# The band mask of the window scores: added by VectorE in PSUM in place of two identity matmuls per tile

### Which function is being tuned?

```python
def attn(x, w_qkv, w_out, b_out):                 # HEADS = 8, KS = 4, ST = 2
    qkv = x @ w_qkv
    starts = arange(0, L - KS + 1, ST)
    idx = starts[:, None] + arange(KS)[None, :]   # windows of 4 rows
    q, k, v = split(qkv[:, idx], 3, axis=-1)      # ... each to heads of 128
    dots = einsum('bnqhd,bnkhd->bnhqk', q, k) * C ** (-0.5)
    o = einsum('bnhqk,bnkhd->bnqhd', softmax(dots), v)
    y = o @ w_out + b_out
    return zeros.at[:, idx].add(y)                # a row is in up to two windows

def ffn(x, W_fc, W_proj):
    y = square(relu(x @ W_fc.T)) @ W_proj.T
    # five steps of mem = 0.9 * mem + y - reset, spikes counted, / 5
    ...

xn = layernorm(x)
out = x + attn(xn, ...) * silu(ffn(xn, ...))
```

### Which lines change?

The two matmuls per tile that write the mask into pS through the identity are left out, and the scores' matmuls start their own accumulation. VectorE adds `away` to pS in place, waits for that, and then takes the maximum.

```diff
@@ -314,13 +314,9 @@
                 E.wait_ge(v_dup, i // 8)
             if i > 0:
                 E.wait_ge(v_sm, i)
-            for b in range(2):
-
-                E.matmul(pS[:, 512 * b: 512 * (b + 1)].rearrange("p (h j) -> p h j", h=4), eye,
-                         away.unsqueeze(1).broadcast_to([128, 4, 128]), start=True, stop=False)
-                for h in range(4 * b, 4 * b + 4):
-                    mm = E.matmul(pS[:, 128 * h: 128 * (h + 1)], qr[:, h, c0: c0 + 128], kr[:, h, c0: c0 + 128],
-                                  start=False, stop=(h % 4 == 3))
+            for h in range(NH):
+                mm = E.matmul(pS[:, 128 * h: 128 * (h + 1)], qr[:, h, c0: c0 + 128], kr[:, h, c0: c0 + 128],
+                              start=True, stop=True)
             mm.then_inc(p_s, 1)
 
         def turn_weights(i):
@@ -545,6 +541,9 @@
         def compact(i):
 
             E.wait_ge(p_s, i + 1)
+            scored = pS[:].rearrange("p (h j) -> p h j", h=NH)
+            own(E.tensor_tensor(scored, scored, away.unsqueeze(1).broadcast_to([128, NH, 128]), ALU.add))
+            E.wait_ge(v_me, me[0])
             E.tensor_reduce(A["cc"][:].rearrange("p (h b) -> p h b", h=NH),
                             pS[:].rearrange("p (h a b) -> p h b a", h=NH, b=8),
                             AX.X, ALU.max).then_inc(v_sm, 1)
```

### What did one profiled run look like?

The page is one execution under the profiler, slowest core; times in us unless marked ns, Lnnn a source line. Parts: engine busy times, 40 slices in busy tenths (PEclk is TensorE's granted clock), DMA queues, the critical chain, the costliest instruction groups (busy, mean ns, idle before and its releaser), DMA issues.

```text
span 1463.2 us, 20428 instructions; the slowest of 8 cores (1461.0 to 1463.2 us)
## 1 busy us (share of the span) xinstructions
PE 1412.4 (97%) x7274; PEld 670.2 (46%) x7274; DVE 647.5 (44%) x1168; ACT 393.3 (27%) x658; POOL 32.3 (2%) x47
## 2 busy tenths in 40 slices
PE   4699999999999999999999999999999999999997
PEld 2244545554555455444444444444444444444443
DVE  4324555455544335246246246245245245245245
ACT  3234333333333333311301311301301301311310
POOL 1000000000000010000000000000000000000000
PEclk9899999999999999999999999999999999999999
DMA  9966545534442636613013113113104104103102
GB/s 201 223 105 118 120 101 86 117 80 104 86 87 61 130 77 194 195 54 98 23 38 107 29 32 106 37 27 110 37 23 114 36 18 120 37 16 93 37 15 86
DMA packets 51137, 123.58 MB, mean 84 GB/s; under 512 B 3680, under 2 KB 18144, under 8 KB 50016
## 3 DMA queue, kind: packets, MB, share of 16 engines
q1 hardware_dynamic: 32944, 84.54, 19.4%
q0 software_dynamic: 18096, 37.75, 16.2%
HBM read 113.89 MB, written 46.14 MB: 109 GB/s over the span
## 4 chain that ended last, share of the span: by engine, by line
PE 94%; DMA 3%; another core or an unknown queue 1%; DVE 1%; issue 0%; ACT 0%; POOL 0%; DVEq 0%; ACTq 0%; POOLq 0%
PE pD L286 30%; PE pO L390 15%; PE pS L390 15%; PE pD L268 14%; PE pD L277 8%; PE pD L295 8%; DMA wq<-w_qkv 3%; PE pS L322 1%; PE pS L319 1%; PE pT L333 1%; PE pO L344 1%; PE pT L307 1%; DVE acc L656 0%; POOL wq L759 0%
## 5 line engine op out<-in xcount | busy, mean ns | idle before, releaser
L413 ACT ACTIVATE hrl<-pD 128x512 bf16<-128x512 f32 x256 | 152.8, 597 | 349.1 <-PE pD L286 341.5
L604 DVE TENSOR_TENSOR hsb<-hrl 128x512 bf16<-128x512 bf16 x256 | 108.3, 425 | 297.1 <-ACT hrl L413 296.9
L268 PE MATMUL pD<-xnT,wq 128*128 128x512 bf16 x1024 | 229.4, 382 | 5.0 <-DMA wq<-w_qkv 3.7
L286 PE MATMUL pD<-xnc,fcA 128*128 128x512 bf16 x1024 | 223.1, 379 | 0.0
L286 PE MATMUL pD<-xnc,fcB 128*128 128x512 bf16 x1024 | 222.3, 379 | 0.0
L268 PEld LDWEIGHTS pD<-xnT,wq 128*128 128x128 bf16 x1024 | 100.5, 98 | 127.4 <-issue 10.3
L286 PEld LDWEIGHTS pD<-xnc,fcB 128*128 128x128 bf16 x1024 | 100.4, 98 | 120.7
L286 PEld LDWEIGHTS pD<-xnc,fcA 128*128 128x128 bf16 x1024 | 99.8, 98 | 119.8
L277 PE MATMUL pD<-wq,xnT 128*128 128x512 bf16 x528 | 122.5, 387 | 10.4 <-DMA wq<-w_qkv 10.4
L488 ACT ACTIVATE gsb<-acc 128x1024 bf16<-128x1024 bf16 x32 | 33.8, 1055 | 336.6 <-DVE acc L656 336.6
L597 DVE SCALAR_TENSOR_TENSOR stt<-bo,pD 128x512 bf16<-128x512 f32 x60 | 41.2, 687 | 169.4 <-PE pD L295 169.4
(11 more groups left out here) (62 smaller groups left out, 869.4 us busy)
## 6 DMA issues: line engine op xcount, KB each, us to landing
xi<-x SPq DMA_DIRECT2D x32, 512.0 KB, 6.3
out<-xi SPq DMA_DIRECT2D x32, 512.0 KB, 3.9
xt<-x SPq DMA_DIRECT2D x24, 512.0 KB, 4.9
xn_sc<-xnT SPq DMA_DIRECT2D x8, 1024.0 KB, 5.1
st_sc<-stt SPq DMA_DIRECT2D x32, 256.0 KB, 2.4
wpr_sc<-w_projT POOLq DMA_DIRECT2D x16, 512.0 KB, 6.9
xnc<-xn_sc SPq DMA_DIRECT2D x8, 1024.0 KB, 9.7
sti<-st_sc SPq DMA_DIRECT2D x32, 256.0 KB, 6.6
```

The source lines that it names most:

```text
L268: mm = E.matmul(bank[:], A["wq"][:, base: base + 128], xnT[:, kc, c0: c0 + 512], start=(kc == 0), stop=(kc == 7))
L286: mm = E.matmul(bank[:], A["fcA" if part < 16 else "fcB"][:, w0: w0 + 128], A["xnc"][:, x0: x0 + 512], start=(kc == 0), stop=(kc == 7))
L413: E.activation(dst, pD[n % 3][:], AF.Relu if kind == "fc" else AF.Copy).then_inc(a_d, 1)
L604: E.tensor_tensor(A["hsb"][:, c0: c0 + 512], hr, hr, ALU.mult).then_inc(v_h, 1)
```

### How long did it take before?

| quantity | before |
| --- | --- |
| time, median of 3 | 1466.4 us |
| profiled execution | 1464.88 us, span 1463.2 us (cores 1461.0 to 1463.2) |
| granted TensorE clock, mean per core | 0.992 to 0.994 |
| PE (matmul) busy | 1412.4 us, 97%, 7274 instructions |
| PEld (weight load) busy | 670.2 us, 46% |
| DVE (VectorE) busy | 647.5 us, 44%, 1168 instructions |
| ACT (ScalarE) busy | 393.3 us, 27% |
| chain that ended last | PE 94%, DMA 3%, DVE 1% |

### What happened to the run time?

The kernel now needs 0.52% more time.

The kernel after took 1473.63 us (median of 5 runs, 1472.65 to 1475.84), the kernel before 1466.41 us beside it: ratio 1.0052, 95% interval 1.0037 to 1.0067. It is slower by 7.2 us, clear of the measurement's uncertainty and well within 2%. In some executions of the kernel before and of the four experiments the granted clock of some cores fell (to between 0.81 and 0.97) and the time was 1.5% to 20% longer; all ratios leave these out.

A forecast was written before the change was run, and what follows sets the result against it. TensorE was taken to set the time, busy 97% with the chain of waits 94% PE. From 1466.4 us, 14.3 us of matmuls came off and 22 us of stalls were added: 1474 us, range 1460 to 1482.

The forecast's parts named there:

- The removed matmuls lie on TensorE's path and are worth 14.3 us.: TensorE's scores block: two identity matmuls of 0.216 us fewer in each of 33 tiles take 14.3 us off the path.
- Everything that VectorE does later in the tile comes 1.32 us later.: VectorE ahead of the maximum: an added pass of 1226 ns plus 0.1 us hand-over delays its later work by 1.32 us.
- The weights of the tile have more room than that.: The tile's weights, computed after the maximum: they have more room than the 1.32 us delay.
- The statistics of the x tile do not have that room: ScalarE's wait for statistics before copying two q groups: room of 0.5 us against a delay of 1.32 us.
- The forecast of 1.0 to 1.1 us: TensorE's stall per tile with statistics: 1.32 us less 0.5, with some 0.2 us for hand-over and refill.
- some 0.2 us for hand-over and refill: Part of the predicted TensorE stall, added to 1.32 us less 0.5: some 0.2 us.
- 21 tiles, 22 us.: Tiles that compute statistics: a stall of 1.0 to 1.1 us in each of 21, 22 us in all; later tiles nearly free.
- Sum 1474 us: Whole kernel: 1466.4 - 14.3 + 22 = 1474 us, a little slower; within 2% given 0.96.
- The way to the other side that was named: ScalarE's copy has more room in most tiles, stall near 0.3 us, time about 1458 us; no chance given for it alone.
- lower clock: Granted clock falling behind the stalls, one of two ways to be slower by over 2%, together given 0.03.

### Why was the prediction right, and which of its terms were off?

The main cause: the pass (VectorE's addition of the mask to the scores) delays the statistics of a later tile of x, which VectorE computes behind it and ScalarE waits for in the midst of its copies out of PSUM. So a bank stays full, and TensorE stalls about 0.94 us in each of the 21 tiles with statistics. Over the attention tiles, from the first tile's weights to the last's, the pass costs 20.6 us against 12.65 us won by leaving the matmuls out. With the wait alone moved behind two more copies the kernel took about 1454 us, 0.9919 of the time before, with the pass still in it.

*The removed matmuls lie on TensorE's path and are worth 14.3 us.* They do. Without them and without any pass the kernel took 0.9909 of the time before, about 13 us less, and most tiles shrank by 0.43 us, as forecast. Over the 32 steps between the first and the last tile that would be 13.8 us; 12.65 us came. Nearly all of the missing 1.1 us is in three tiles, each the first of a block of 512 rows, that take 15.96 us without the pass in place of 15.60: their first v group waits for VectorE's copy of the last normalised x tile. TensorE waits there 0.8 us in three times (0.4 at most), with the pass or without it, and not at all in the kernel before. The two matmuls had covered that copy. The prediction did not ask what stood behind the time it took away.

*Everything that VectorE does later in the tile comes 1.32 us later.* The pass took 1231 ns on average, and the maximum behind it started 1.34 us after the pass did (at 323.16 and 321.82 us). The page "VectorE: DVE Perf Modes" of the Trainium skill, in its section on the trn2 errata, gives an f32 addition of two tensors as (N + 151)/0.96 ns, which is an estimate of 1224 ns for 1024 elements; the trace agrees, with PSUM as source and as result.

*The weights of the tile have more room than that.* True, with one tile at the limit: the first that has four dense groups between scores and weights in place of six took 11.80 us against 11.70 us without the pass. It has no statistics, so these 0.10 us are put down to the chain of weights itself, and no other tile without statistics grew.

*The statistics do not have that room: ScalarE copies two finished q or k groups out only when they have come, with 0.5 us to spare.* This was the decisive step, and it held. In the kernel before, the copy that frees the bank ended 0.52 us ahead of the start of the group that writes it. The delay of 1.34 us less 0.52, and 0.13 us from the end of the copy to the first matmul, make 0.95 us, and the tiles grew from 15.60 us (no pass) to 16.54, by 0.94 us. The forecast of 1.0 to 1.1 us took some 0.2 us for hand-over and refill where 0.13 us was measured; that term was the one too large. The page "PSUM — Partial Sum Buffer" of the Trainium skill, in its section on engine and sequencer instructions, says that ScalarE's and VectorE's queues are strict FIFO; by that rule a copy whose bank is full cannot pass the wait ahead of it, and the trace agrees: ScalarE was idle for 3.46 us, in the last 3.0 of them with a finished group in a bank. That the place of this wait is the cause is shown twice: moving it took the stalls away (0.9919 of the time before), and the same move in the kernel before changed nothing (1.0001).

*21 tiles, 22 us.* 21 tiles stalled, and those behind them did not. 21 x 0.94 is 19.7 us. Against the kernel without a pass, two tiles lost 0.35 us more than 0.94 (a pause of VectorE, below), two others 0.31 and 0.19 us more, for a reason that was not looked for, and two 0.31 us less, because TensorE was late in them anyhow; in one more tile the pause and the lateness cancel. The 21 come to 20.5 us.

*Sum 1474 us; measured 1473.6 us.* The mechanism was right; that the sum is so close is luck: the gain was taken 1.6 us too large (14.3 for 12.65) and the stalls 1.4 us too large (22 for 20.6), and the two cancelled. The way to the other side that was named, more room in most tiles than in the one read, did not occur, since the tiles are alike. No lower clock came behind the stalls: the granted clock of the attention part stayed at 1.00, that of the cores at 0.991 to 0.994.

### What carries over to other kernels?

When work moves from a saturated engine to one that is half idle, do not stop at the moved work's own consumer: follow the receiving engine's queue onward, and look for every other engine that waits for something issued later in it; an in-order queue hands the delay to whatever stands behind that wait, here copies with nothing to do with the mask. Read the room as the time from the end of the delayed instruction to the moment its result is first needed, in the stage where it is smallest. Here the remedy was one line, the wait moved behind the copies that were ready, and it turned 0.5% slower than the kernel before into 0.8% faster.

### What did the runs show of the hardware that was not expected?

VectorE pauses at fixed places of its program. Three of the 21 tiles with statistics, seven tiles apart, are longer than their like by about 0.35 us: 16.89, 16.89 and 16.94 us in the kernel after, 17.33, 17.32 and 17.37 with the matmuls kept and the pass added. In each of the three, and nowhere else between the first and the last tile with statistics, the timeline after (core 2) has a small VectorE instruction that starts 0.46 us after the end of its predecessor, though it waits for nothing else:

```profile
191.97 0.25 DVE L569 RECIPROCAL cr<-cz 128x16 f32<-128x16 f32 x1 [0.46 <-DVE cz L567]
...
308.73 0.29 DVE L560 TENSOR_TENSOR cw<-cw,cm 128x128 f32<-128x128 f32 x1 [0.46 <-DVE cm L558]
...
425.88 0.29 DVE L558 TENSOR_REDUCE cm<-cw 128x16 f32<-128x128 f32 x1 [0.46 <-DVE cw L552]
```

In the tile after the second of them the same instruction starts 0.10 us after the end of its predecessor (325.27 after 324.88 + 0.29). In the kernel after with the wait moved, it is the same three instructions, at 185.6, 295.5 and 405.6 us, so the pause goes with the place in the program and not with the time: in both kernels, counting all records of VectorE, those of its sequencer too, 256 lie between one and the next. There the pauses cost nothing, nor in the kernel before, which has them too:

```profile
250.69 0.25 DVE L570 RECIPROCAL cr<-cz 128x16 f32<-128x16 f32 x1 [0.46 <-DVE cz L568]
...
428.35 0.25 DVE L570 RECIPROCAL cr<-cz 128x16 f32<-128x16 f32 x1 [0.46 <-DVE cz L568]
```

These two are 384 records apart. No tile of the kernel before was longer for them, since they fit into the room: behind the first of them the copy that frees the bank ended at 255.23 us and the group that writes it began at 255.40 (250.22 + 24 x 0.216), 0.17 us of room in place of 0.52. Once the pass had used the room up, each of the three pauses cost its 0.35 us. What makes VectorE pause was not tried and stays open.
